# Attention A's causal mask: quarter-array matmuls for the triangles, an outer product for the constant block

### What does this kernel compute?

```
q, k, v = heads(Wq, bq), heads(Wk, bk), heads(Wv, bv)        # 16 heads of 8
scores = einsum('bhqd,bhkd->bhqk', q, k) / SCALE
scores = where(arange(256)[None, :] > arange(256)[:, None], -1e12, scores)
probs = softmax(scores)
attn = einsum('bhqk,bhkd->bhqd', probs, v)
```

### What does the change do?

Before, four matmuls wrote the mask of a unit: each has 64 rows and 128 outputs (all keys) and writes the columns of 64 queries for four heads. Now, in attention A, each has 64 rows and 64 outputs and writes only the block in which its 64 keys and its 64 queries are the same positions: one matmul for each quarter of the array. The block in which the keys lie wholly behind the queries is a constant; it comes from two free rows of each half's stack, rows 6 and 14: key rows hold -1e30 for the second 64 keys and query rows hold 1 for the first 64 queries. Eight small DMAs at the start write these rows, four for each of two buffers. The score matmuls keep their number and size, and attention B keeps its mask.

```diff
-            def mask_pair(bk, u):
+            def mask_pair(bk, br, u):

                 if UNITS[u][0] != UNITS[u][1]:
                     return
                 w.wait_ge(s_wa, WMASK)
+                if br == 0:
+                    for n in range(2):
+                        for i in range(2):
+                            r, own = slice(64 * i, 64 * i + 64), slice(64 * n, 64 * n + 64)
+                            mm(bk[own, i].rearrange("p (h q) -> p h q", h=4)[:, :, own], maskb[r, n, own], bc(identb[r, r], 4), True, False)
+                    return
                 for n in range(2):
                     for i in range(2):
                         r, o = slice(64 * i, 64 * i + 64), bk[:, i].rearrange("p (h q) -> p h q", h=4)
                         mm(o[:, :, 64 * n:64 * n + 64], maskb[r, n], bc(identb[r, r], 4), n == 0, False)
...
                 if br == 0:
                     wait_a(w, b)
+                    w.wait_ge(d_k[b % 2], 64)
                     pair_scores(b, max_bank(b, u), u, MAX_A).then_inc(s_mx, 1)
...
+            def causal_rows(s):
+
+                w.wait_ge(s_k1[s], 2)
+                for n, stack in enumerate((qsA[s], ksA[s])):
+                    for i in range(2):
+                        rows = stack[64 * i + 6:64 * i + 15:ROWS_A].bitcast(F32)
+                        e.dma_start(rows, I["causal"][2 * n:2 * n + 2].unsqueeze(1).broadcast_to([2, H // 2, S // 2])).then_inc(d_k[s], 16)
...
+            causal_rows(0)
             stack_a(e, w, 0, sync_a, d_ar[0])
...
             stack_b(e, w, 0, sync_b, d_br[0])
+            causal_rows(1)
```

More of the change, by code:

```diff
@@ L151, in build @@
         d_a0, d_wo = sem("d_a0"), sem("d_wo")
+        d_k = [sem(f"d_k{i}") for i in range(2)]
         d_c = [sem(f"d_c{i}") for i in range(2)]
@@ L421, in max_pair @@
                     w.wait_ge(s_mr, g if b else g - 1)
-                mask_pair(max_bank(b, u), u)
+                mask_pair(max_bank(b, u), br, u)
                 if br == 0:
                     wait_a(w, b)
+                    w.wait_ge(d_k[b % 2], 64)
                     pair_scores(b, max_bank(b, u), u, MAX_A).then_inc(s_mx, 1)
@@ L433, in exp_pair @@
                 exp_free(w, b, br, u)
-                mask_pair(exp_bank(b, u), u)
+                mask_pair(exp_bank(b, u), br, u)
                 w.wait_ge(d_c[br], (64, 32)[br] * (b + 1))
@@ L1828, in layout @@
     a["sel"] = (k % 8 == 2 * np.arange(4)[None, :, None] + m // 64).astype(np.float32)
+    t = np.arange(256)
+    causal = np.stack([t < 64, (128 <= t) & (t < 192), (64 <= t) & (t < 128), 192 <= t]).astype(np.float32) * np.array([[1], [1], [BIG], [BIG]], np.float32)
+    a["causal"] = (causal.view(np.uint32) >> 16).astype(np.uint16).view(np.float32)
     def side_by_side(name, *parts):
```

### What does the profiler show before the change?

One profiled execution on the slowest core, in us unless ns is written; L12 is line 12 of the kernel. 1 busy time (PEld: TensorE's weight loads), 2 busy tenths in 40 slices (PEclk: granted clock), 3 DMA queues, 4 the chain that ended last, 5 costly groups with the idle time before them and its releaser, 6 DMA issues.

```text
span 218.8 us, 5193 instructions; the slowest of 8 cores (216.9 to 218.8 us)
## 1 busy us (share of the span) xinstructions
PE 181.2 (83%) x2168; PEld 134.1 (61%) x2168; DVE 147.1 (67%) x310; ACT 94.8 (43%) x150; POOL 75.7 (35%) x91
## 2 busy tenths in 40 slices
PE   0558395966499999899999897999999999929993
PEld 0447374734387765688766676667676665517783
DVE  6699889697478876877775676676943222146982
ACT  2221225013355255557354547445496763232440
POOL 8479409289053386036054202100002413050020
PEclk9999859699679999999999999999999999995699
DMA  5962983200812300920320750000000000001001
GB/s 118 293 200 62 235 201 85 60 2 3 249 49 59 89 7 19 232 48 20 85 47 3 185 112 3 4 2 3 0 9 0 3 0 4 0 0 51 0 1 48
DMA packets 18440, 14.19 MB, mean 65 GB/s; under 512 B 6112, under 2 KB 14752, under 8 KB 18416
## 3 DMA queue, kind: packets, MB, share of 16 engines
q1 hardware_dynamic: 16560, 10.44, 18.8%
q10 hardware_dynamic: 1728, 3.15, 6.0%
q0 software_dynamic: 128, 0.26, 0.4%
HBM read 3.68 MB, written 0.52 MB: 19 GB/s over the span
## 4 chain that ended last, share of the span: by engine, by line
PE 57%; DVE 19%; issue 7%; ACT 6%; POOL 6%; ACTq 2%; DMA 2%; POOLq 1%; DVEq 0%
PE ps L376 16%; PE psm L376 14%; PE pse L376 13%; PE psv L376 8%; DVE R L970 6%; ACT PT L1401 3%; PE ps L473 3%; ACTq L326 2%; DMA xs<-in_x 2%; POOL tc_ L262 1%; POOL pB L267 1%; DVE tc_ L941 1%; ACT OT L1412 1%; POOL xn L1618 1%; DVE tc_ L262 1%
## 5 line engine op out<-in xcount | busy, mean ns | idle before, releaser
L970 DVE TRANSPOSE_TENSOR_REDUCE R<-psm 128x32 f32<-128x1024 f32 x42 | 52.3, 1246 | 24.9 <-PE psm L376 24.8
L1401 ACT ACTIVATE PT<-pse 128x1024 f32<-128x1024 f32 x42 | 43.1, 1025 | 28.6 <-PE pse L376 25.8
L376 PE MATMUL psm<-qsB,ks 63*128 63x512 f32 (+1 forms) x144 | 22.8, 423 | 1.3 <-DVE R L970 1.3
L376 PE MATMUL pse<-qsB,ks 64*128 64x512 f32 (+1 forms) x144 | 23.3, 428 | 0.0
L376 PE MATMUL pse<-identb,maskb 64*128 64x256 bf16 x128 | 13.2, 286 | 7.1 <-ACT PT L1401 5.1
L1412 ACT ACTIVATE OT<-psv 128x512 f32<-128x512 f32 x16 | 9.6, 600 | 15.8 <-PE psv L376 15.8
L1628 POOL TENSOR_TENSOR zz<-zz,yy 128x256 f32<-128x256 f32 x4 | 2.9, 728 | 37.4 <-DVE zz L1015 37.4
L376 PE MATMUL ps<-xs,wqx 128*128 128x256 f32 x72 | 12.6, 322 | 2.6 <-DVE wqx L1138 2.6
L376 PEld LDWEIGHTS psm<-qsB,ks 63*128 63x128 f32 (+1 forms) x144 | 12.2, 186 | 3.9 <-DVE R L970 1.7
L376 PE MATMUL psm<-identb,maskb 64*128 64x256 bf16 x128 | 13.2, 286 | 1.5 <-DVE R L970 1.4
L376 PEld LDWEIGHTS pse<-qsB,ks 64*128 64x128 f32 (+1 forms) x144 | 11.8, 188 | 2.8 <-issue 1.1
(11 more groups left out here) (256 smaller groups left out, 390.4 us busy)
## 6 DMA issues: line engine op xcount, KB each, us to landing
qsB<-pB ACTq DMA_DIRECT2D x12, 256.0 KB, 5.0
qsB<-pB SPq DMA_DIRECT2D x12, 256.0 KB, 4.6
qsA<-pA SPq DMA_DIRECT2D x22, 64.0 KB, 2.0
ksA<-pA SPq DMA_DIRECT2D x22, 64.0 KB, 2.0
tables<-in_tables SPq DMA_DIRECT2D x1, 640.0 KB, 9.6
hT<-in_folds SPq DMA_DIRECT2D x1, 576.0 KB, 8.4
xs<-in_x SPq DMA_DIRECT2D x2, 256.0 KB, 6.7
pB<-in_Wxk SPq DMA_DIRECT2D x1, 384.0 KB, 6.1
```

Of the source, the lines that this page charges most:

```text
L376: return e.matmul(o, l, r, start=start, stop=stop, skip_group_check=True)
L970: e.tensor_reduce(red, max_bank(b, u)[:].rearrange("p i (c q) -> p (i c) q", q=32), AX.X, ALU.max, apply_transpose=True).then_inc(s_mr, 1)
L1401: e.activation(PT[g % 4], exp_bank(b, u)[:], ACT.Exp, scale=(8.0 ** -0.5, 0.125)[br]).then_inc(s_pt, 1)
```

### What were the times without the change?

| | |
|---|---|
| median of 3 runs | 222.71 us (220.46 to 225.16) |
| the profiled execution | 220.62 us, its span 218.8 us |
| TensorE matmul busy | 181.2 us (83%), 2168 instructions |
| VectorE busy | 147.1 us (67%) |
| ScalarE busy | 94.8 us (43%) |
| GpSimd busy | 75.7 us (35%) |
| chain that ended last | PE 57%, DVE 19%, issue 7%, ACT 6%, POOL 6% |
| TensorE busy, 90 to 110 us | 19.28 us |
| TensorE busy, 110 to 130 us | 18.57 us |
| TensorE's granted clock, mean of the core | 0.938 |

### What was predicted before the run?

Where masks are made, TensorE was taken as the limit, its mask time counting almost in full. Division changes less saved rounds gave +1.3 us, partly hidden in waits: about +0.5 us, 223.2 us, 8 chances in 10 between 219.5 and 226.0.

### Faster or slower?

Change in run time: +0.65%.

The kernel became slower by 0.65%: the ratio to the kernel before is 1.0065, with a 95% interval from 1.0033 to 1.0097. The medians of 14 runs each are 222.81 us (221.95 to 224.52) and 221.69 us (219.81 to 225.16). It is a small loss, well clear of noise. Now and then an execution falls in a slower state, in which the cores of one die show a lower clock and take some per cent longer; every ratio and mean here is taken from the other executions.

A forecast was written before the change was run, and what follows sets the result against it.

The forecast's parts named there:

- the saved rounds: In attention A's 32 masks per score buffer, one round instead of two was to save 0.11 us each, 3.5 us.
- Quarters run side by side: In attention A's masks, four quarters were to take one round; likely because 48 matmuls with v take only 1.50 us.
- A change of the array's division costs time: Around masks: 0.10 us per change, about three more in an exponential-and-maximum step, 0.30 us against 0.22 us saved.
- 16 steps at nearly full price: Over 16 steps of exponential and maximum, the division changes less the saving give +1.3 us, part of it hidden in waits.
- The small DMAs count zero: At the start, the eight small DMAs run before the first maxima need them and were counted as zero.
- a place where a saved round is worth more: At half clock the saving was to be a little more than 3.5 us, if going from halves to quarters drains nothing.

### Why was the prediction right in its verdict, and which steps were not?

The prediction was 223.2 us and no real change; the median is 222.81 us, 0.65% above the kernel before by the ratio, within the range of 219.5 to 226.0. That the two times lie so close is partly luck. The forecast was a rise of 0.5 us from a median of three runs, 222.71 us; over 14 runs the kernel before has 221.69, and the rise was 1.1 us by the medians and 1.4 us by the ratio, more than twice what was forecast.

**The main cause.** Masks in quarters of the array (64 rows by 64 outputs), among score matmuls in halves (64 rows by 128 outputs), save nothing at full clock, because the changes of the array's division around them cost more than the saved rounds: a step with two masks and their scores went from 0.99 to 1.13 us. And with quarters in the first 68 us TensorE's granted clock is lower. With quarters in the first 12 of attention A's 32 masks alone, the mean granted clock fell from 0.937 to 0.925, as in the whole change, and the mean core span rose by 0.92 us. With quarters in the last 20 alone the clock stayed at 0.938 and the span rose by 0.43 us. Together that is 1.35 us of the 1.39 us that the change cost on the mean core. On the slowest core, which is the metric, neither part alone is clear of zero (ratios 1.0031, 0.9993 to 1.0068, and 0.9996, 0.9961 to 1.0032); the split rests on the mean core.

**Quarters run side by side: right.** It was argued from the product with v. Masks of eight quarters took 0.35 us at full clock and masks of four 0.24, so a round of four takes 0.11 us, half of what two rounds took before. The Trainium skill, TensorEngine Tiling (Array Packing), section The Solution, lists 64x64 as four independent tiles; these runs agree.

**A change of the array's division costs time: right, its size too small.** The prediction took 0.10 us for each of three more changes in a step. From scores in halves to a mask in quarters it is 0.11 us (0.33 instead of 0.22). From the mask to the scores it is about 0.13 us (0.24 us, of which the round is 0.11), and there are two of these. A step with both masks was to cost 0.08 us more and costs 0.14 (1.13 against 0.99 us). The Trainium skill, TensorEngine Tiling (Array Packing), section Key Properties, says that changing the tiling mode drains TensorE; the time lost at each change in the trace agrees with it. The price is nearly the same time at either clock, and so a step at half clock, where a saved round is worth twice as much, is no longer than before (1.80 and 1.82 us).

**16 steps at nearly full price: mis-sized.** The prediction counted 16 steps with two masks, 1.3 us, and let waits hide part, for 0.5 us. There are 12 such steps; the other eight masks stand alone and cost at most some 0.02 us each. Between starts of ScalarE's exponentials only the stretch from 87 to 104 us grew at full clock, from 17.0 to 17.4 us; the two after it, which had 22.7 and 53.0 us, grew by less than 0.1 us each, where TensorE waited less for VectorE and ScalarE. With the late quarters alone the mean core lost 0.43 us. That this is near the forecast 0.5 us is luck: each step was dearer and fewer of them counted.

**The small DMAs count zero: right.** With rows and DMAs in place and the old masks, the ratio was 1.0009 (0.9982 to 1.0036).

**Missing: the clock.** This is the step that failed most. The prediction spoke of half clock only as a place where a saved round is worth more, and gave a change of the clock itself no term. The mean clock was 0.9369 before and is 0.9242 after. In the profiles the half-clock stretch that begins between 20 and 28 us ends later on most cores (mean clock from 36 to 40 us 0.93 before, 0.65 after). The early quarters cost 0.92 us of mean span. At most about 0.3 us of it is the longer steps, by the timeline of core 7: two of the four early steps with both masks ran at full clock there, 0.14 us more each, and two at half clock, no longer than before. The rest, some 0.6 to 0.9 us, goes with the clock and is the largest term that the prediction lacked. The size is an estimate, since no run changed the clock alone.

What TensorE did ahead of the lower clock is known: the same matmuls of scores and projections, with masks of one round where there were two. A kernel whose masks had two rounds of quarters, with the same changes of division, kept 0.935. So the changes of division alone don't bring the lower clock. Whether it was the one round instead of two or the four matmuls instead of eight isn't separated, that kernel had only four runs, and nothing here measured how the chip decides.

**Still open.** The eight masks between 51 and 68 us cost 0.64 us (quarters in the first 12 masks less quarters in the first 4) or 0.74 us (in the last 28 less in the last 20) of mean span. The step times leave at most some 0.3 us of it to longer steps on core 7; the share of the clock was not measured by itself.

### What carries over to other kernels?

Halving a small matmul's share of the array need not save its time when its neighbours are divided otherwise: compare the round saved (0.11 us here at full clock) with the changes of division around it (0.11 and 0.13 us). Grouping the work by division would save changes; it wasn't tried here. Count starts, not busy time, because busy time fell by 2.8 us in the mask groups here without any gain. And compare the granted clock before and after, even for a change that only makes TensorE's work lighter: here it came out lower where the early masks were made lighter, and the first four such masks cost 0.28 us of mean span ahead of a wait, the eight later ones 0.64 to 0.74 us.

### What did the runs show of the hardware?

- Going from quarters (64 rows by 64 outputs) to halves (64 rows by 128 outputs) costs about 0.13 us at full clock and about as much at half clock (0.12 to 0.16 us, by whether a round there is taken as 0.24 or as 0.20 us); from halves to quarters it is 0.11 us at either clock.
- Four quarters at once on 256 columns take 0.11 us at full clock, the difference between masks of eight and of four.
- Mean granted clocks of a core over 28 runs of one kernel lay between 0.91 and 0.95, and a core's span goes with them, by about 77 us for each unit (correlation 0.66). One low stretch on a single core can set the time of the slowest core: in the profile after, core 4 had a clock of 0.71 from 92 to 96 us and ended last, at 222.2 us, while the others ended at 217.9 to 221.6 us.
